# A two-layer kernel: layer 0 ordered by batch, rank copies moved to another engine, routing spread over other steps

## The diff under test

In stage 0 of layer 0 the folds go by batch (`FOLDS[0]`), with `mid_tiles(0)` between the folds of batch 0 and those of batch 1; the rank products of stage 1 are spread among `mid_tiles(1)` to `mid_tiles(3)` and behind them. The copies `rank_b` go from VectorE to ScalarE, and a semaphore (`s_effrd`) marks the reading of the folded product. The fourth piece of the rank weights is loaded ahead of the first block of x. The splits of x and of the shared expert's weights stand at other places. In layer 1 the gate product goes from before step 5 to behind step 2, the sums, the logits and the rest of the routing from steps 4 to 8 to steps 0 to 5, and the results and the split of the first chosen expert's weights to correspondingly earlier steps.

```diff
@@ -34,6 +34,9 @@
 RING = 4
 MID_TILES = BLOCKS * KT
 MID_PAIRS = BLOCKS
+
+
+FOLDS = [[(0, 0), (1, 0), (0, 1), (1, 1)], [(0, 0), (0, 1), (1, 0), (1, 1)]]
 
 
 PARTS = [[(0, 0, THIRD), (1, THIRD, N)],
@@ -181,6 +184,7 @@
         s_lra_sb = sem("rank_a_copied")
         s_lrb_sb = sem("rank_b_copied")
         s_fold = sem("fold_done")
+        s_effrd = sem("effective_product_copied")
         s_eff = sem("effective_ready")
         s_xhi = sem("x_hi_ready")
         s_xlo = sem("x_lo_ready")
@@ -215,7 +219,7 @@
 
 
         def split_at(unit, q):
-            return 10 + q if unit == 1 else free_after(unit, q) + LAG + 1
+            return 7 + q if unit == 1 else free_after(unit, q) + LAG + 1
 
         @block.sync
         def _(sp):
@@ -236,8 +240,8 @@
             load_w2(0, 1)
             load_base(0)
             load_w2(0, 2)
+            load_w2(0, 3)
             load_x(0)
-            load_w2(0, 3)
             load_x(1)
             load_x(2)
             for c in range(CHUNKS):
@@ -306,6 +310,11 @@
                                         scale=par[:, C_ROWS + b:C_ROWS + b + 1])
                 last.then_inc(s_lra_sb, 1)
 
+            def rank_b(stage, lh):
+                act.wait_ge(s_lrb, KT * stage + lh + 1)
+                n = slice(lh * P, (lh + 1) * P)
+                a.activation(lr_b[:, n], LRB_PS[:, n], ACT.Identity).then_inc(s_lrb_sb, 1)
+
             def x_half(blk):
                 act.wait_ge(s_x[blk], 16)
                 a.activation(x_hi[:, blk, :, :], x[:, blk, :, :], ACT.Identity).then_inc(s_xhi, 1)
@@ -322,17 +331,19 @@
                 return {}
 
             rank_a(0)
+            rank_b(0, 0)
             x_half(0)
             x_half(1)
+            rank_b(0, 1)
+            x_half(2)
             gelu_pair(0, ACT.Gelu, no_bias)
-            x_half(2)
             gelu_pair(1, ACT.Gelu, no_bias)
-            gelu_pair(2, ACT.Gelu, no_bias)
             act.wait_ge(s_fold, B * KT)
             rank_a(1)
+            rank_b(1, 0)
             x_half(3)
-            gelu_pair(3, ACT.Gelu, no_bias)
-            a.preload_act_table(ACT.Gelu_apprx_tanh)
+            gelu_pair(2, ACT.Gelu, no_bias)
+            rank_b(1, 1)
 
             def weight_hi(unit, q):
                 act.wait_ge(s_land[q], 16 * (unit + 1))
@@ -350,12 +361,14 @@
                                             accum_out=sums[:, 2 * h + i, k, b:b + 1])
                 last.then_inc(s_xhi, 1)
 
-            x1_half(0)
             weight_hi(0, 0)
-            x1_half(1)
-            x1_half(2)
             weight_hi(0, 1)
-            x1_half(3)
+            gelu_pair(3, ACT.Gelu, no_bias)
+            weight_hi(0, 2)
+            weight_hi(0, 3)
+            a.preload_act_table(ACT.Gelu_apprx_tanh)
+            for blk in range(BLOCKS):
+                x1_half(blk)
 
             for g in range(STEPS):
                 n, q = divmod(g, PAIRS)
@@ -370,9 +383,8 @@
                 if g == PAIRS * BLOCKS:
                     act.wait_ge(s_biases, 1)
                 gelu_pair(MID_PAIRS + g, ACT.Gelu_apprx_tanh, expert_bias)
-                if g < 2:
-                    weight_hi(0, 2 + g)
-                if g == 5:
+                if g == 2:
+                    a.preload_act_table(ACT.Exp)
                     act.wait_ge(s_shift, 1)
                     a.activation(probs[:, :, :], z[:, :, :], ACT.Exp).then_inc(s_exp, 1)
                     a.preload_act_table(ACT.Gelu_apprx_tanh)
@@ -436,18 +448,17 @@
                                  .to_broadcast([P, B, 2 * E]), ALU.add))
             v.tensor_scalar(mod[:, :, 0:E], mod[:, :, 0:E], 1.0, None, ALU.add).then_inc(s_mod, 1)
 
-            def rank_b(stage, lh):
-                dve.wait_ge(s_lrb, KT * stage + lh + 1)
-                n = slice(lh * P, (lh + 1) * P)
-                v.tensor_copy(lr_b[:, n], LRB_PS[:, n]).then_inc(s_lrb_sb, 1)
-
             def effective(stage, lh, b):
                 dve.wait_ge(s_base[stage], 16)
-                dve.wait_ge(s_fold, stage * B * KT + lh * B + b + 1)
+                dve.wait_ge(s_fold, stage * B * KT + FOLDS[stage].index((lh, b)) + 1)
                 n = slice(lh * P, (lh + 1) * P)
-                step(v.tensor_tensor(eff[:, b, :, :],
-                                     EFF_PS[b].rearrange("p (k n) -> p k n", k=KT)[:, :, n],
-                                     base_w[:, :, n], ALU.add))
+                at = stage * B * KT + FOLDS[stage].index((lh, b)) + 1
+                if at > 1:
+                    dve.wait_ge(s_eff, at - 1)
+                v.tensor_tensor(eff[:, b, :, :],
+                                EFF_PS[b].rearrange("p (k n) -> p k n", k=KT)[:, :, n],
+                                base_w[:, :, n], ALU.add).then_inc(s_effrd, 1)
+                dve.wait_ge(s_effrd, at)
                 step(v.tensor_copy(eff_hi[stage][:, b, :, n], eff[:, b, :, :]))
                 v.tensor_tensor(eff_lo[stage][:, b, :, n], eff[:, b, :, :],
                                 eff_hi[stage][:, b, :, n].bitcast(fp32),
@@ -481,32 +492,31 @@
                                            down_ps[:, (blk % 2) * KT + dt, :], ALU.mult,
                                            ALU.add).then_inc(s_evac, 1)
 
-            rank_b(0, 0)
             effective(0, 0, 0)
-            effective(0, 0, 1)
             x_rest(0, 0)
-            rank_b(0, 1)
             effective(0, 1, 0)
             x_rest(1, 0)
+            effective(0, 0, 1)
             effective(0, 1, 1)
             x_rest(2, 0)
-            for blk in range(BLOCKS - 1):
-                mid_split(blk)
-            rank_b(1, 0)
+            mid_split(0)
+            mid_split(1)
+            x_rest(3, 0)
+            mid_split(2)
             effective(1, 0, 0)
             effective(1, 0, 1)
-            x_rest(3, 0)
-            rank_b(1, 1)
+            weight_lo(0, 0)
             effective(1, 1, 0)
             effective(1, 1, 1)
-            mid_split(BLOCKS - 1)
+            mid_split(3)
             layer0_result(0)
-            weight_lo(0, 0)
+            weight_lo(0, 1)
             layer0_result(1)
             x_rest(0, 1)
             layer0_result(2)
-            weight_lo(0, 1)
+            weight_lo(0, 2)
             layer0_result(3)
+            weight_lo(0, 3)
 
             def aggregate():
                 head, proprio = sums[:, 0, :, :], sums[:, 3, :, :]
@@ -625,25 +635,25 @@
                 if g >= RING:
                     dve.wait_ge(s_dn, g - RING + 1)
                 split_pair(MID_PAIRS + g, h_hi[:, g % RING, :, :], h_lo[:, g % RING, :, :])
-                if g < 2:
-                    weight_lo(0, 2 + g)
-                if 2 <= g < 5:
-                    x_rest(g - 1, 1)
-                if g == 4:
+                if g == 0:
                     dve.wait_ge(s_xhi, 2 * BLOCKS)
                     aggregate()
-                if g == 5:
+                if g == 1:
+                    x_rest(1, 1)
+                if g == 2:
                     route_logits()
-                if g == 6:
+                    x_rest(2, 1)
+                if g == 3:
                     route_probs()
                     route_slot(0)
-                if g == 7:
+                if g == 4:
                     route_slot(1)
-                if g == 8:
+                    x_rest(3, 1)
+                if g == 5:
                     route_weights()
                     route_biases()
                 for n in range(len(VISITS)):
-                    if g == max(n * PAIRS + PAIRS - 1 + LAG, 9 + n):
+                    if g == max(n * PAIRS + PAIRS - 1 + LAG, 6):
                         result(n)
                 for u in range(1, UNITS):
                     for q in range(PAIRS):
@@ -688,15 +698,16 @@
                         last = rank_rows(LRB_PS[:, lh * P:(lh + 1) * P], rows_sb, r, k, r * KT + k)
                 last.then_inc(s_lrb, 1)
 
-            def fold(stage, lh):
+            def fold(stage, lh, b):
                 pe.wait_ge(s_lra_sb, stage + 1)
                 pe.wait_ge(s_lrb_sb, KT * stage + lh + 1)
-                for b in range(B):
-                    for k in range(KT):
-                        at = k * D + lh * P
-                        last = mm(EFF_PS[b][:, at:at + P], lr_a[:, b, k * P:(k + 1) * P],
-                                  lr_b[:, lh * P:(lh + 1) * P], start=True, stop=True)
-                    last.then_inc(s_fold, 1)
+                if lh == 1:
+                    pe.wait_ge(s_effrd, stage * B * KT + FOLDS[stage].index((0, b)) + 1)
+                for k in range(KT):
+                    at = k * D + lh * P
+                    last = mm(EFF_PS[b][:, at:at + P], lr_a[:, b, k * P:(k + 1) * P],
+                              lr_b[:, lh * P:(lh + 1) * P], start=True, stop=True)
+                last.then_inc(s_fold, 1)
 
             pe.wait_ge(s_aux, 16)
             rank_bias(0)
@@ -715,14 +726,9 @@
             last.then_inc(s_modps, 1)
             rank_side_a(0, 1)
```

(45 more changed lines are left out.)

## The program it belongs to

```python
# layer 0 (B=2, T=1024, D=256, rank 8); w comes from the condition, per batch
w = gelu(c @ W1 + bias1) @ W2 + bias2
a1, b1, a2, b2 = [t.reshape(B, D, R) for t in jnp.split(w, 4, axis=-1)]
u = einsum('btd,bdr->btr', x, a2)
mid = einsum('btd,dl->btl', x, base_down) + einsum('btr,blr->btl', u, b2)
mid = gelu(mid)                                    # exact
v = einsum('blr,btl->btr', b1, mid)
out = einsum('btl,kl->btk', mid, base_up) + einsum('bkr,btr->btk', a1, v)
x = x + (x + out)
# layer 1: 4 experts of width 1024, top 2 of 4 per batch, and a shared expert
gate_logits = concat(full_agg, hp_agg, wp_agg) @ gate_w + gate_b   # means over parts of T
gate_logits = gate_logits * (1.0 + scale) + shift
topk_w, topk_i = top_k(softmax(gate_logits), 2)    # weights normed to sum 1
y_e = gelu_tanh(x @ ew1[e] + eb1[e]) @ ew2[e] + eb2[e]
x = x + (x + sum_e w_be[:, e] * mask[e] * y_e + shared)
```

## Baseline

| | value |
|---|---|
| median of 3 runs | 340.17 us (336.68 to 341.39) |
| the profiled execution: time, span | 339.41 us, 337.6 us |
| TensorE matmul busy | 316.0 us (94%) |
| VectorE busy | 174.4 us (52%) |
| ScalarE busy | 112.0 us (33%) |
| chain that ended last: PE, DVE, DMA, ACT | 82%, 8%, 3%, 3% |

### Profiler output for the unedited kernel

How to read it: one execution, slowest core, us unless ns; L and a number is a source line. 1 busy time by engine, 2 the same in 40 slices (tenths; PEclk the granted TensorE clock), 3 DMA queues, 4 the chain that set the end, 5 groups by cost and what they waited for, 6 DMA issues and landing times.

```text
span 337.6 us, 3790 instructions
## 1 busy us (share of the span) xinstructions
PE 316.0 (94%) x1504; PEld 256.5 (76%) x1504; DVE 174.4 (52%) x271; ACT 112.0 (33%) x176; POOL 1.4 (0%) x22
## 2 busy tenths in 40 slices
PE   4879979879789999999999999999999999999995
PEld 3467658658568888888888888888888888888884
DVE  2053867476434667556652647626366443354442
ACT  3423425742143143424433153322344131222220
POOL 1000000000000000000000000000000000000000
PEclk9999999979989999999999999999999999999999
DMA  7999400000000332322230012401001000000101
GB/s 257 387 426 379 182 1 3 0 0 0 2 0 0 127 124 62 124 64 62 63 124 2 0 56 71 124 0 64 1 0 62 2 0 0 2 0 0 46 19 62
DMA packets 6370, 24.46 MB, mean 72 GB/s; under 512 B 712, under 2 KB 712, under 8 KB 5328
## 3 DMA queue, kind: packets, MB, share of 16 engines
q1 hardware_dynamic: 6352, 24.22, 20.1%
HBM read 22.12 MB, written 2.10 MB: 72 GB/s over the span
## 4 chain that ended last, share of the span: by engine, by line
PE 82%; DVE 8%; DMA 3%; ACT 3%; issue 1%; SPq 1%; DVEq 0%
PE up_ps L659 14%; PE up_ps L661 14%; PE up_ps L660 14%; PE down_ps L659 12%; PE down_ps L660 12%; PE down_ps L661 12%; DMA w<-w 3%; DVE x_lo L458 2%; PE down_ps L697 2%; ACT x_hi L348 1%; PE down_ps L671 1%; ACT act_out L318 1%; DVE h_lo L466 1%; DVE wa_lo L471 1%; DVE x L480 1%
## 5 line engine op out<-in xcount | busy, mean ns | idle before, releaser
L464 DVE CAST h_hi<-act_out 128x1024 fp32r<-128x1024 f32 x48 | 33.3, 695 | 121.9 <-ACT act_out L318 121.9
L318 ACT ACTIVATE act_out<-up_ps,bias_sel 128x512 f32<-128x512 f32 x64 | 44.1, 689 | 118.6 <-PE up_ps L661 118.6
L466 DVE TENSOR_TENSOR h_lo<-act_out,h_hi 128x1024 fp32r<-128x1024 f32 x48 | 58.8, 1225 | 1.6
L659 PE MATMUL up_ps<-x_hi,wa_lo 128*128 128x512 f32 x128 | 51.5, 402 | 4.7 <-DVE wa_lo L471 3.7
L661 PE MATMUL up_ps<-x_lo,wa_hi 128*128 128x512 f32 x128 | 51.0, 399 | 0.0
L660 PE MATMUL up_ps<-x_hi,wa_hi 128*128 128x512 f32 x128 | 50.9, 398 | 0.0
L659 PE MATMUL down_ps<-h_hi,wa_lo 128*128 128x512 f32 x128 | 50.1, 391 | 0.0
L660 PE MATMUL down_ps<-h_hi,wa_hi 128*128 128x512 f32 x128 | 49.9, 390 | 0.0
L661 PE MATMUL down_ps<-h_lo,wa_hi 128*128 128x512 f32 x128 | 49.9, 389 | 0.0
L318 ACT ACTIVATE act_out<-up_ps,par 128x512 f32<-128x512 f32 x32 | 21.8, 687 | 55.5 <-PE up_ps L661 55.5
L659 PEld LDWEIGHTS up_ps<-x_hi,wa_lo 128*128 128x128 f32 x128 | 24.7, 193 | 11.0 <-DVE wa_lo L471 4.6
(11 more groups left out here) (122 smaller groups left out, 318.4 us busy)
## 6 DMA issues: line engine op xcount, KB each, us to landing
landing<-experts SPq DMA_DIRECT2D x20, 512.0 KB, 4.0
w<-w SPq DMA_DIRECT2D x8, 1024.0 KB, 15.8
x<-xT SPq DMA_DIRECT2D x4, 512.0 KB, 13.9
yT<-x SPq DMA_DIRECT2D x8, 256.0 KB, 2.1
base_w<-base SPq DMA_DIRECT2D x2, 256.0 KB, 7.4
par<-small SPq DMA_DIRECT2D x1, 313.0 KB, 2.9
w1s<-w SPq DMA_DIRECT2D x1, 256.0 KB, 3.4
auxs<-aux SPq DMA_DIRECT2D x1, 36.0 KB
```

The lines of the kernel that those rows point to most:

```text
L318: a.activation(act_out[:, pair % 2, j, :], up_ps[:, 2 * (pair % 2) + j, :], func, **bias(j)).then_inc(s_gelu, 1)
L464: v.tensor_copy(hi, src).then_inc(s_hi, 1)
L466: v.tensor_tensor(lo, src, hi.bitcast(fp32), ALU.subtract).then_inc(s_split, 1)
L659: mm(dst, w_lo, v_hi, start=start, stop=False)
```

## Forecast, written ahead of the run

TensorE was taken to bound the kernel, busy for 316.0 of 337.6 us. Gains of 3.5, 5.3, 4.5 and 1.1 us sum to 14.4, so 340.2 - 14.4 = 326 us, range 320.5 to 332.5.

## Timing with the edit

Change in run time: -4.6%.

The changed kernel takes 322.4 us (median of 4 runs, 321.56 to 323.34); the kernel before took 338.43 us (4 runs, 335.31 to 341.39). The ratio is 0.9544, with a 95% interval of 0.9492 to 0.9596: 4.6% faster.

The account below looks back on a forecast made before the run.

Parts of the forecast that it names:

- the term for layer 0: Folds' 4.6 us wait for rank-row copies, and bias matmuls ahead of the first middle tile: idle time alone counted, 3.5 us won.
- Only TensorE's idle time before 101 us, and the matmuls behind each pause, can be won: Whole kernel: TensorE runs almost without a gap from 101 us, so reordering wins only earlier idle time and slower matmuls behind pauses.
- The wait of layer 1's third step for its weights: Layer 1, third step: splitting weights earlier removes a 3.6 us wait and 1.6 us of slow matmuls, 5.3 us in all.
- The waits of the gate product and of the first step behind the routing's logits: Layer 1: later gate product and earlier sums win 4.5 us; removing the shifted-logits wait wins 1.1 us with its slow matmul.
- The fear beside it: Layer 1, step 2: two ScalarE table loads with a wait between, ahead of the next gelu, could stop TensorE again.
- The copies to ScalarE: Layer 0: rank copies leave VectorE and a middle tile stands between copy and fold; counted within the 3.5 us.
- The way to no gain, 341 us: Rank copies behind `x_half` and step 2 table loads stop TensorE, giving back all 14 us; within 2% had chance 0.09.
- The slow pace behind a pause: Matmuls after TensorE waits: eight behind layer 1's weights wait come 0.43 us apart instead of 0.23, 1.6 us more.

## Afterwards

### Why the prediction was right, and where it was off

The predicted 326 us lies 3.6 us above the 322.4 us measured, inside the range of 320.5 to 332.5. The gain was forecast at 14.4 us from 340.2 us and came out at 16.0 us, from the 338.43 us that four runs of the kernel before give. The waits were named rightly; the term for layer 0 was made of the wrong parts, and that it came close is in part luck.

**The main cause.** TensorE bounds the kernel, and it had stood still, for other engines' work, in four places before 101 us; what it waited for was ordered behind work that was not yet needed, or was asked for with no matmuls in between. The new order took 9.3 us of idle time away, and the same 1,504 matmuls ran in 309.3 us instead of 316.0, in layer 1 because the slow pace behind the pauses went with them; about 2.3 us of these 6.7 lie in layer 0, where the pace also differs between executions of one order. Putting back layer 0 alone cost 4.0 us, the places of the weight splits alone 7.1 us, the steps of the routing alone 7.5 us.

**Only TensorE's idle time before 101 us, and the matmuls behind each pause, can be won.** Right. Between the seventh up step and the end both kernels take the same time (337.6 - 100.03 = 237.6 and 321.6 - 84.09 = 237.5).

**The wait of layer 1's third step for its weights, forecast at 5.3 us (3.7 idle, 1.6 slow pace).** Right in mechanism: 5.9 us in the traces. With the splits of the weights alone put back, the wait of 3.59 us returned with slow matmuls behind it. About 0.5 us was missed, since the first matmul behind each of the two waits stands in the profile with 0.50 us from its start to its end, where in an unbroken row one ends every 0.23 us.

**The waits of the gate product and of the first step behind the routing's logits, forecast at 4.5 and 1.1 us.** Right in mechanism; 5.3 us in the traces for the two together, 0.3 less than forecast: the gate product takes 1.24 us at the fast pace and not the 0.8 us that was assumed. The fear beside it, two table loads on ScalarE with a wait between them, did occur (0.21 us of Exp between two loads of 1.28 us) and cost TensorE nothing, as an up and a down step stood between.

**Layer 0, forecast at 3.5 us.** This is the step that was off. The prediction said that the folds and rank products are moved and not removed, and counted idle time alone. The traces give 4.7 us, of which idle time is 2.4: from 16.9 to 50.6 us TensorE was busy for 28.98 of 33.70 us before and for 31.35 after. The rows are before, after, and the kernel before with its two long waits filled:

```profile
16.90:50.60 33.70, 28.98 (x224) 22.48 (x221) 20.79 (x40) 10.33 (x15) 0.00 (x0) 1.00 0.62 247
...
16.90:50.60 33.70, 31.35 (x245) 24.57 (x241) 24.11 (x40) 16.89 (x29) 0.00 (x0) 1.00 0.65 247
...
16.90:50.60 33.70, 27.78 (x247) 21.64 (x240) 23.09 (x42) 12.67 (x24) 0.00 (x0) 1.00 0.61 248
```

The other 2.3 us are pace: the four bias matmuls took 1.06 us instead of 2.00, and the slow pace ended at about 25 us instead of 30. That pace is not shown to be the new order's doing. With layer 0 alone put back, TensorE was idle for 4.7 us again, but the bias matmuls took 1.05 us in their old place, and layer 1 began 3.0 us later than in the changed kernel. In the third row the old order ran fast throughout, was idle for 5.9 us, and reached layer 1 only 1.1 us later. So the idle term was too large by 1.1 us, a term for the pace was missing, and the two errors partly cancel. By the medians putting layer 0 back costs 4.0 us.

**The copies to ScalarE.** The prediction read the wait of 2.4 us in layer 0 rightly as a copy behind other VectorE work, and named both the new engine and the block put between copy and fold. It counted them as one term, and that was right: with the copies back on VectorE but the new order kept, that wait stayed away and the kernel took 323.7 us; with the old order kept and the copies on ScalarE it took 323.2 us; with both old, 326.4 us.

**The way to no gain, 341 us.** In it ScalarE's late rank copies, and its table loads at step 2, stop TensorE again and give back all 14 us (from 326 that makes 340, not 341). It did not occur. No wait of TensorE in layer 1 is left, and the copies on ScalarE behind `x_half` cost at most the 1.0 us before the second fold.

The slow pace behind a pause was taken from two rows of the chain. Filling both pauses of the kernel before with useless matmuls, behind which the real ones started no sooner, brought 3.2 us back between the first and the seventh up step. The whole differs by more, 338.4 against 332.6 us in the medians and 6.8 us in the two profiled executions, but 3.6 us of the latter lie in layer 0, which the filling leaves as it was. So of what the two waits cost, about a third was the pace behind them. The Trainium skill, in "Perfetto Trace Analysis", section "Matmul Optimizations", says that the matmul engine scales its power with utilization and that matmuls should therefore follow back to back; this experiment agrees with it, with matmuls 0.43 us apart behind a pause of 2.3 us and 0.23 us apart where it was filled. Not every pause did this: behind one of 2.43 us in layer 0, in the kernel with layer 0 alone put back, the matmuls of 128 columns took 1.13 us for eight, the fast pace.

### What to carry to other kernels

Where TensorE bounds the kernel, look at each of its waits for the engine that released it, and ask what that engine did just before: work needed later than the thing waited for is to be moved behind it, or to another engine, or a block of matmuls put between. Do not stop at the name that the profile gives: two waits put down to "issue" here ended about 0.1 us behind a copy on another engine. Price such a wait at its length plus the matmuls behind it at the slow pace; here, for the two long waits of layer 1, that added about half to their length. And do not add up an offload and a reordering that shorten the same wait.

### What the runs showed that was not expected

The kernel before varies more than the changed one: 335.31 to 341.39 us against 321.56 to 323.34 us. A source of it can be seen in layer 0. The program up to the first middle block is the same in the kernel before, in the kernel with layer 0 alone put back and in the one with filled waits, and yet the profiled executions differ. Before, in the timeline of TensorE:

```profile
22.75 2.05 PE L697 MATMUL down_ps<-lr_b,lr_a 128*128 128x128 f32 x8 [1.19 <-DVE lr_b L442]
24.72 2.07 PE L666 MATMUL down_ps<-auxs 8*128 8x256 f32 x4
```

and with the later waits filled:

```profile
22.51 1.13 PE L697 MATMUL down_ps<-lr_b,lr_a 128*128 128x128 f32 x8 [1.38 <-DVE lr_b L442]
23.57 1.13 PE L666 MATMUL down_ps<-auxs 8*128 8x256 f32 x4
```

The same eight matmuls take 2.05 or 1.13 us, the four bias matmuls behind them 2.07 or 1.13, and the first up step of layer 1 begins at 60.13 us in the one and at 56.52 us in the other (58.44 us with layer 0 alone put back). The matmuls 0.43 us apart in the first middle block were six before, none with the waits filled and six with layer 0 alone put back; there the second fold and the bias matmuls had already run fast. The Trainium skill, "TensorE: Matmul & The Clock Gate", section "What's actually happening", says that the number of matmuls at the slow clock changes from run to run of one kernel; these traces agree. How much of the 4.7 us of layer 0 is owed to that chance and how much to the new order stays open: three pairs of traces give 1.1, 3.0 and 4.7 us, the medians 4.0.

The changed layer 0 varied less in the traces at hand. With the new order layer 1 began at 55.47, 55.39 and 55.78 us in the changed kernel, in the one with the routing steps put back and in the one with the copies back on VectorE, and at 56.48 us in the one with the weight splits put back, with its added wait of 0.96 us. A reason can be seen in the kernel with the copies on VectorE: its matmuls ahead of the second fold ran fast, and the gain went into a longer wait for the copy, 2.84 us instead of 0.99. There a faster pace ahead of a wait was worth nothing, since the wait ended with another engine's work.
